# First layer's softmax scaling moved from VectorE to GpSimd, with new orders of steps and new PSUM banks

### What does this kernel compute?

```python
def _gat_heads(x, adj, W, a):
    O = W.shape[-1]
    Wh = jnp.einsum('bnf,hfo->bhno', x, W)
    f1 = jnp.einsum('bhno,ho->bhn', Wh, a[:, :O])
    f2 = jnp.einsum('bhno,ho->bhn', Wh, a[:, O:])
    e = f1[:, :, :, None] + f2[:, :, None, :]
    e = jnp.where(e > 0, e, LEAKY_ALPHA * e)
    e = jnp.where(adj[None, None] > 0, e, NEG_INF)
    attn = jax.nn.softmax(e, axis=-1)
    return jnp.einsum('bhnm,bhmo->bhno', attn, Wh)
...
    h = jax.nn.elu(_gat_heads(enc_inputs, adj, W_heads, a_heads))
    h = jnp.transpose(h, (0, 2, 1, 3)).reshape(B, N, -1)
    out = _gat_heads(h, adj, W_out[None], a_out[None])[:, 0]
    out = jax.nn.elu(out)
    ffn = jnp.maximum(out @ w1 + b1, 0.0) @ w2 + b2
...
    x = _layernorm(x + _L0_gnn_ref(x, adj, ...), axis=-1)
    x = _layernorm(x + _L1_gnn_ref(x, adj, ...), axis=-1)
```

### What was edited?

The reciprocal stays on VectorE as `recip1`. The multiplication becomes GpSimd's `normalise1`, which waits for the semaphore of the reciprocal. The tables of all four engines get other places, and most results another bank.

```diff
     "vector": [
...
-        ("normalise1", (16, 19, 21, 28, 37, 46, 58, 73)),
+        ("recip1", (15, 19, 21, 28, 38, 45, 57, 73)),
...
-        ("x1", (117, 124, 155, 159, 189, 191, 209, 219)),
+        ("x1", (114, 132, 151, 156, 182, 186, 216, 218)),
...
     "gpsimd": [
...
-        ("em_loa", (12, 16, 19, 22, 26, 30, 37, 38)),
...
-        ("em_lob", (14, 18, 20, 23, 28, 35, 41, 42)),
...
+        ("normalise1", (6, 8, 11, 16, 22, 24, 28, 39)),
+        ("wo_lo", (7, 9, 12, 13)),
+        ("em_lob", (14, 21, 23, 30, 33, 40, 46, 51)),
+        ("em_loa", (15, 17, 20, 26, 31, 37, 44, 50)),
...
-            def normalise1(g):
-                b = g % R_E1
+            def recip1(g):
                 dve.wait_ge(s_e1, g + 1)
                 V.reciprocal(r1[g][:, :], sum1[g][:, :]).then_inc(s_r1, 1)
-                dve.wait_ge(s_r1, g + 1)
-                V.tensor_tensor(e1[b][:, :, :], e1[b][:, :, :], per_head(r1[g][:, :]), ALU.mult).then_inc(s_p1, 1)
...
+            def normalise1(g):
+                b = g % R_E1
+                pool.wait_ge(s_r1, g + 1)
+                P.tensor_tensor(e1[b][:, :, :], e1[b][:, :, :], per_head(r1[g][:, :]), ALU.mult).then_inc(s_p1, 1)
```

More of the change, by code:

```diff
@@ L12 @@
         ("warm", (0,)),
-        ("features0", (1, 3, 5, 19, 24, 26, 36, 80)),
-        ("spread_a", (2, 4, 6, 8)),
[3 rows of a table removed]
-        ("colsum", (21,)),
-        ("project_bv", (23,)),
[3 rows of a table removed]
-        ("features_out_a", (39, 43, 55, 64, 75, 87, 95, 100)),
-        ("features_out_b", (41, 48, 60, 71, 77, 91, 102, 105)),
[3 rows of a table removed]
[L28 to L33, removed]
[6 rows of a table removed]
-        ("out_projection", (155, 170, 173, 182, 186, 193, 197, 198)),
+        ("features0", (1, 2, 4, 12, 27, 32, 40, 63)),
+        ("spread_a", (3, 5, 7, 9)),
[3 rows of a table added]
+        ("colsum", (19,)),
+        ("project_bv", (21,)),
[3 rows of a table added]
+        ("features_out_a", (41, 45, 51, 61, 73, 84, 100, 107)),
+        ("features_out_b", (43, 50, 55, 70, 78, 87, 104, 110)),
[3 rows of a table added]
+        ("transpose_gat", (71, 79, 88, 99, 108, 111, 132, 133)),
+        ("ffn_up", (75, 83, 94, 103, 112, 114, 136, 138)),
+        ("ffn_down", (80, 91, 98, 106, 116, 118, 142, 144)),
+        ("transpose_x1", (109, 115, 122, 124, 140, 143, 159, 162)),
+        ("queries", (119, 131, 149, 166)),
+        ("keys", (120, 130, 151, 168)),
[6 rows of a table added]
+        ("out_projection", (157, 173, 176, 181, 186, 191, 197, 198)),
     ],
     "vector": [
-        ("x_lo", (0, 3)),
-        ("a_split", (1,)),
+        ("a_split", (0,)),
+        ("x_lo", (1, 3)),
         ("w_lo0", (2,)),
@@ L49 @@
         ("masks", (10,)),
[3 rows of a table removed]
[L53 to L59, removed]
[21 rows of a table removed]
-        ("at_norm", (208, 222, 232, 238, 249, 263, 270, 272)),
[4 rows of a table removed]
-        ("final_norm", (254, 258, 261, 269, 274, 285, 286, 287)),
+        ("masks_late", (11,)),
[3 rows of a table added]
@@ L87 @@
+        ("bias_bo", (18,)),
+        ("elu1b", (22, 26, 35, 58, 59, 70, 76, 108)),
+        ("elu1a", (23, 27, 31, 42, 55, 65, 87, 106)),
+        ("attn_hi", (29, 36, 53)),
+        ("wo_out", (33, 40, 50, 67, 75, 88, 117, 130)),
+        ("wo_fold", (34, 47, 56, 68, 85, 90, 124, 134)),
[21 rows of a table added]
+        ("at_norm", (208, 221, 234, 242, 253, 262, 271, 273)),
[4 rows of a table added]
+        ("final_norm", (252, 257, 264, 267, 275, 285, 286, 287)),
     ],
     "scalar": [
-        ("x_hi", (0, 1, 3, 4, 16, 27, 29, 50)),
-        ("w_hi", (2, 5, 6)),
@@ L91 @@
-        ("wh_out0", (7, 8, 11, 25, 40, 46, 58, 96)),
-        ("wh_out1", (9, 10, 12, 17, 37, 65, 72, 95)),
-        ("wo_hi", (13, 14, 30, 38)),
[3 rows of a table removed]
[L97 to L111, removed]
[4 rows of a table removed]
-        ("rb_out", (152, 164, 172, 178, 185, 191, 198, 199)),
+        ("w_hi", (0, 4, 6)),
@@ new lines @@
+        ("x_hi", (1, 2, 3, 7, 24, 25, 26, 51)),
+        ("wh_out0", (5, 9, 10, 18, 42, 52, 62, 97)),
+        ("wh_out1", (8, 11, 12, 13, 39, 63, 71, 107)),
+        ("wo_hi", (14, 15, 16, 19)),
[3 rows of a table added]
+        ("colsum_out", (30,)),
+        ("p1t_out", (32, 36, 43, 55, 66, 77, 84, 105)),
+        ("exp_hb", (37, 45, 57, 70, 74, 86, 95, 113)),
+        ("exp_ha", (38, 46, 48, 61, 73, 85, 100, 112)),
+        ("em_hib", (40, 54, 64, 78, 81, 96, 101, 116)),
+        ("em_hia", (41, 50, 56, 67, 82, 91, 106, 119)),
@@ new lines @@
+        ("exp2", (68, 80, 87, 99, 108, 115, 128, 130)),
+        ("p2t_out", (76, 83, 94, 104, 111, 117, 132, 135)),
+        ("exp_gat", (79, 90, 98, 109, 118, 121, 137, 138)),
+        ("gt_out", (88, 93, 103, 114, 123, 124, 143, 144)),
+        ("hidden_out", (92, 102, 110, 120, 125, 126, 147, 149)),
+        ("x1t_hi_out", (122, 127, 133, 136, 150, 153, 166, 170)),
+        ("q_out", (129, 142, 159, 176)),
+        ("k_out", (131, 141, 161, 177)),
+        ("v_out", (134, 139, 146, 162, 167, 173, 190, 197)),
[4 rows of a table added]
@@ L117 @@
+        ("rb_out", (157, 164, 175, 178, 186, 191, 198, 199)),
     ],
     "gpsimd": [
-        ("x_lo_rest", (0, 1, 4, 6, 9, 17)),
-        ("w_lo2", (2,)),
+        ("x_lo_rest", (0, 2, 4, 5, 10, 18)),
+        ("w_lo2", (1,)),
         ("wout_sum", (3,)),
-        ("wo_lo", (5, 7, 8, 11)),
-        ("attn_lo", (10, 27, 33)),
-        ("em_loa", (12, 16, 19, 22, 26, 30, 37, 38)),
-        ("x_beta", (13, 15, 21, 24, 25, 34, 36, 58)),
-        ("em_lob", (14, 18, 20, 23, 28, 35, 41, 42)),
[6 rows of a table removed]
+        ("normalise1", (6, 8, 11, 16, 22, 24, 28, 39)),
@@ L133 @@
+        ("wo_lo", (7, 9, 12, 13)),
+        ("em_lob", (14, 21, 23, 30, 33, 40, 46, 51)),
+        ("em_loa", (15, 17, 20, 26, 31, 37, 44, 50)),
+        ("attn_lo", (19, 25, 36)),
+        ("x_beta", (27, 29, 32, 34, 38, 42, 62, 64)),
[6 rows of a table added]
     ],
@@ L136 @@
 BANKS = {
[11 rows of a table removed]
-    "gat": (1, 2, 5, 2, 5, 0, 0, 1),
-    "gt": (0, 2, 1, 0, 3, 2, 0, 3),
-    "hid": (0, 3, 0, 1, 5, 5, 2, 1),
[14 rows of a table removed]
-    "bvo": (4,),
-    "cs": (2,),
[11 rows of a table added]
+    "gat": (4, 3, 4, 6, 0, 1, 1, 0),
+    "gt": (1, 0, 1, 1, 0, 0, 0, 1),
+    "hid": (7, 7, 7, 1, 1, 0, 3, 4),
[14 rows of a table added]
+    "bvo": (0,),
+    "cs": (1,),
 }
@@ L1154, in _ @@
                 "masks_late": masks_late, "fold_heads": fold_heads, "fold_split": fold_split, "wo_fold": wo_fold,
-                "bias_bo": bias_bo, "attn_hi": attn_hi, "mask1": mask1, "max1": max1, "normalise1": normalise1,
+                "bias_bo": bias_bo, "attn_hi": attn_hi, "mask1": mask1, "max1": max1, "recip1": recip1,
                 "elu1a": lambda g: elu1(g, 0), "elu1b": lambda g: elu1(g, 1),
@@ L1244, in _ @@
                 "spread_r3": spread_r3,
-                "x_lo_rest": x_low, "w_lo2": lambda _: w_low(2), "attn_lo": attn_lo, "wout_sum": sum_w_out,
+                "x_lo_rest": x_low, "w_lo2": lambda _: w_low(2), "attn_lo": attn_lo, "normalise1": normalise1, "wout_sum": sum_w_out,
                 "em_loa": lambda g: em_low(g, 0), "em_lob": lambda g: em_low(g, 1), "wo_lo": w_out_low, "x_beta": x_beta, "gat_b2": gat_plus_b2, "x1_bo": x1_plus_bo,
```

### What does the profiler show before the change?

How to read it: one execution, slowest core, us unless ns; L and a number is a source line. 1 busy time by engine, 2 the same in 40 slices (tenths; PEclk the granted TensorE clock), 3 DMA queues, 4 the chain that set the end, 5 groups by cost and what they waited for, 6 DMA issues and landing times.

```text
span 163.5 us, 4870 instructions; the slowest of 8 cores (161.4 to 163.5 us)
## 1 busy us (share of the span) xinstructions
PE 151.1 (92%) x1224; PEld 131.8 (81%) x1224; DVE 128.3 (78%) x386; ACT 124.2 (76%) x426; POOL 75.8 (46%) x93
## 2 busy tenths in 40 slices
PE   5997999999999999999999989999999799999960
PEld 2445998999999989989998978988988679789640
DVE  1459409767789795979899899899989989598693
ACT  4244599999999999794856336559999999999900
POOL 0043491676853086772769643266331122253413
PEclk9998699999999999999999999999999999999998
DMA  4899993000000000000000000000000000001112
GB/s 62 229 309 329 289 301 129 0 0 4 2 0 4 2 0 2 6 0 0 4 2 0 0 6 0 2 4 0 0 6 2 0 4 2 6 0 36 66 64 98
DMA packets 4210, 8.05 MB, mean 49 GB/s; under 512 B 468, under 2 KB 2772, under 8 KB 3928
## 3 DMA queue, kind: packets, MB, share of 16 engines
q1 hardware_dynamic: 4128, 7.74, 15.6%
q10 hardware_dynamic: 56, 0.01, 0.0%
HBM read 6.70 MB, written 1.05 MB: 47 GB/s over the span
## 4 chain that ended last, share of the span: by engine, by line
PE 65%; issue 11%; DVE 9%; ACT 6%; DMA 4%; SPq 1%; DVEq 1%; POOLq 0%; POOL 0%; ACTq 0%
PE psum L533 6%; PE psum L578 5%; PE psum L503 5%; DMA e_all<-w_heads 4%; PE psum L504 4%; PE psum L657 4%; PE psum L505 4%; PE psum L586 3%; PE psum L648 3%; PE psum L685 3%; PE psum L544 3%; PE psum L514 2%; PE psum L545 2%; PE psum L546 2%; ACT e_all L848 2%
## 5 line engine op out<-in xcount | busy, mean ns | idle before, releaser
L1194 POOL TENSOR_TENSOR em_lo<-em_all,em_hi 128x512 fp32r<-128x512 f32 x16 | 21.7, 1360 | 15.7 <-ACT em_hi L763 15.7
L1240 POOL TENSOR_TENSOR rstd<-ve,neg_half 128x1 f32<-128x1 f32 x24 | 14.6, 610 | 28.6 <-DVE ve L1056 28.6
L848 ACT ACTIVATE e_all<-e_all,nb 128x128 f32<-128x128 f32 x64 | 24.9, 402 | 0.0
L544 PE MATMUL psum<-wout_hi,em_lo 128*128 128x256 f32 x64 | 19.7, 307 | 0.1
L545 PE MATMUL psum<-wout_lo,em_hi 128*128 128x256 f32 x64 | 18.0, 282 | 0.0
L546 PE MATMUL psum<-wout_hi,em_hi 128*128 128x256 f32 x64 | 18.0, 282 | 0.0
L721 ACT ACTIVATE wh<-psum,one 128x344 f32<-128x344 f32 (+1 forms) x24 | 13.6, 602 | 5.4 <-PE psum L505 5.2
L533 PE MATMUL psum<-p1t,wh 128*128 128x128 f32 x128 | 16.8, 278 | 0.5 <-DVE em_all L1012 0.3
L503 PE MATMUL psum<-w_hi,xt_lo 128*128 128x344 f32 x44 | 16.4, 374 | 0.3 <-DVE p3t_all L947 0.2
L533 PEld LDWEIGHTS psum<-p1t,wh 128*128 128x128 f32 x128 | 15.4, 191 | 1.4 <-issue 1.3
L504 PE MATMUL psum<-w_lo,xt_hi 128*128 128x344 f32 x44 | 14.7, 334 | 0.0
(11 more groups left out here) (150 smaller groups left out, 478.8 us busy)
## 6 DMA issues: line engine op xcount, KB each, us to landing
x_all<-w_out SPq DMA_DIRECT2D x1, 1024.0 KB, 10.8
xn<-x SPq DMA_DIRECT2D x1, 1024.0 KB, 15.2
out<-fin SPq DMA_DIRECT2D x8, 128.0 KB, 1.7
ffn_w<-w_ffn SPq DMA_DIRECT2D x1, 768.0 KB, 11.5
tail<-w_attn SPq DMA_DIRECT2D x3, 256.0 KB, 14.3
e_all<-w_heads SPq DMA_DIRECT2D x2, 344.0 KB, 6.2
xt<-x_t SPq DMA_DIRECT2D x1, 512.0 KB, 7.8
e_all<-w_heads SPq DMA_DIRECT2D x1, 336.0 KB, 7.9
```

What stands on the lines that cost most here:

```text
L544: mm(dst, lo, wout_hi[:, t, :], start=(t == 0), stop=False)
L848: last = activation(e3[g % R_E3][:, i, :], e3[g % R_E3][:, i, :], ACT.Exp, bias=nb3[g][:, i:i + 1], accum_out=sum3[g][:, head:head + 1])
L1194: P.tensor_tensor(em_lo[g % R_EL][:, part, :], em[g % R_EM][:, part, :], em_hi[g % R_EL][:, part, :].bitcast(fp32), ALU.subtract).then_inc ...
L1240: P.tensor_tensor(rstd[i][g][:, :], ve[i][g][:, :], neg_half[:, :], ALU.pow).then_inc(s_rstd[i], 1)
```

### What were the times without the change?

| what | before |
|---|---|
| median of 3 runs | 165.27 us (164.23 to 167.06) |
| the profiled execution: time, span | 165.0 us, 163.5 us |
| spans of the 8 cores | 161.4 to 163.5 us |
| TensorE (PE) busy | 151.1 us, 92% |
| weight loads (PEld) busy | 131.8 us, 81% |
| VectorE (DVE) busy | 128.3 us, 78% |
| ScalarE (ACT) busy | 124.2 us, 76% |
| GpSimd (POOL) busy | 75.8 us, 46% |
| chain of waits | PE 65%, issue 11%, DVE 9%, ACT 6%, DMA 4% |

### What was predicted before the run?

TensorE was taken to set the pace from about 5 to 156 us, with VectorE handing it work late at 80 to 100 us. 165.3 - 1.9 = 163.4 us, range 160.2 to 167.0 us.

### Did it help?

Slower: a run takes 1.5% more time than it did.

| | before | after |
|---|---|---|
| median | 164.88 us (4 runs, 164.23 to 167.06) | 167.24 us (4 runs, 167.18 to 167.64) |
| ratio, 95% interval | 1 | 1.0154 (1.011 to 1.0198) |
| spans of the cores in the profiled execution | 161.4 to 163.5 us | 164.6 to 166.1 us |

The kernel became 1.5% slower. By this measure the kernel before takes 162.1 to 162.6 us on three chips, and the kernel after 165.4 us.

The account below looks back on a forecast made before the run.

Parts of the forecast that it names:

- The step that failed: VectorE, ahead of the stretches where it is 92% busy: a third of the freed 5.6 us, 1.9 us, is gained.
- The second part of that step: New order on the engines: counted only as a gain, 1.9 us, by what it draws forward of VectorE's freed time.
- 5.6 us leave VectorE: VectorE, first half: eight multiplications of 703 ns go, 5.6 us, and only the reciprocals of 173 ns stay.
- slower VectorE operations beside a busier GpSimd: VectorE: with its idle time, takes up the rest of the 5.6 us beyond the 1.9 us gained; no separate size.
- GpSimd's price and room: GpSimd, first half: 1360 ns per multiplication, about 10.9 us; fits 9.3 us free at 40-60 us, 7.1 at 60-80.
- The named way to the other side: TensorE's second projection: low halves queue behind GpSimd multiplications, four waits lose 5.4 us, giving 168.8 us; over 2% slower: 0.16.

### Why was the prediction wrong?

It said 163.4 us, a little faster, with 167.0 us as the upper end; 167.24 us was measured, 1.5% slower (1.1 to 2.0%).

**The step that failed: that the new order draws a third of the 5.6 us forward, a gain of 1.9 us.** The prediction took the stretches from 80 us on, in which VectorE is busy for 92%, as limited by VectorE, and valued the time taken off it at a third. When VectorE's multiplication was cut from 128x512 to 128x4 in the old kernel, 4.2 us in all, with the orders and banks as they were, VectorE's busy time fell by 3.5 us (124.8 against 128.3) and the span by 0.3 us (ratio 0.9983, 0.9956 to 1.001). The work removed lay ahead of those stretches (the last multiplication begins at 74 us), and taking it off gained next to nothing behind them. A high busy share some way behind the work that is removed doesn't make that work valuable.

**The second part of that step was mis-stated in sign: the new tables did not harvest, they cost.** With the move alone, in the tables and banks of before, the kernel took 166.05 us (ratio 1.0062, 1.0016 to 1.0109; span +0.8 us). With the new tables and banks it takes 167.24 us (span about +3.2 us). So the main cause of the measured outcome is the new orders and banks: about 2.4 of the 3.2 us of span, and 1.5 of 2.5 us by the times. They need the move (with the multiplication back on VectorE they take 173.28 us), but with it they are still longer than the old ones were without it. The prediction had no term for them except a gain. Orders and banks were changed together, so how much of this is the banks is not shown. That an order fits an assignment of work doesn't say that it is as short as another order for another assignment.

**"5.6 us leave VectorE": they did not, on balance.** VectorE was busy for 129.2 us, before for 128.3. The 5.6 us came back as held time, the time by which VectorE instructions exceed their usual duration: operations that work on SBUF waited for GpSimd's instruction to end, 1.38 us for a clamp of 0.28 us. Held time rose from 8.0 us before to 11.6 us with the move alone in the old tables and 13.7 us after. In the new tables the rise is there without the move: with the multiplication put back on VectorE and GpSimd as little busy as before (77.7 us), held time was still about 14 us, 12 of them outside the multiplications. The prediction named "slower VectorE operations beside a busier GpSimd" only as a place where some of the gain goes; it was as large as the whole. What it costs was measured by cutting it, with low halves that were filled with zeros and not computed, and a form of the clamp that is not held: 2.7 us less in the old kernel gave 1.5 us, 5.5 us less in the new one 2.1 us. At the lower of these rates, 0.4, the 3.6 us more of the move alone are worth 1.4 us, which with the 0.3 us gained leaves 1.1, near the 0.8 us measured; and the 5.7 us more of the kernel after are worth some 2 us, so a part of what the new tables cost is held time too. Both are upper estimates, since the fills are also shorter on GpSimd than the subtractions. It is not all: cut to 8.2 us, the level of the old kernel, the new one still has a span 1.2 us above the old.

**GpSimd's price and room were about right.** The prediction took 1360 ns from the neighbouring subtraction; the multiplication took 1076 ns, 8.6 us in all in place of 10.9. It fitted: seven of the eight began 0.14 us behind their reciprocal, six of them on a GpSimd that had been idle.

**The named way to the other side** gave 168.8 us by low halves queued behind multiplications. The time came out 1.6 us below it, but for other reasons: none of the 16 subtractions started right behind a multiplication (the three that follow one in GpSimd's order came 0.7 to 1.2 us later, when ScalarE had the high half ready), and TensorE has no wait for one of these low halves in the profile.

**Still open:** which places in the new tables cost the rest. TensorE does 1.0 us less work than before between 45 and 60 us, and 1.45 us less between 135 and 150 us, where the chain of waits turned from TensorE alone to 46% ScalarE exponentials, with one stop of TensorE of 1.1 us before the second layer's scores of graph 6 (the old order had one of 1.0 us before those of graph 4). What of that stretch's order causes the loss was not tried by itself, nor was GpSimd's multiplication cut in place in the new tables. Three waits for banks were: with those results in other banks the time stayed (167.51 us). Two kernels that joined the early part of one set of tables with the late part of the other at 115 us were 2.1 and 3.3 us longer than the kernel whose early part they had; the joint itself costs, and they settled nothing.

### What carries over to other kernels?

Before work is moved off an engine, cut that work in place and time it: here 4.2 us less on VectorE gave 0.3 us, so a move could hardly have earned much in those orders. Price a move from VectorE to GpSimd with both sides of it, since GpSimd can hold VectorE operations on SBUF for the whole of its instruction, and which ones it meets depends on the orders; look at the minimum, the median and the maximum of a line, not at its mean, to see it in a profile made before. And when a change brings new static orders with it, time the move in the old orders first: the two had effects of different size here, and a busy TensorE (151.1 and 151.8 us) didn't tell them apart.

### What did the runs show of the hardware?

- A VectorE instruction that reads and writes SBUF can be held by a GpSimd instruction that was there first, and then ends a fixed time behind it, 0.15 us for the clamp and 0.54 us for the mask addition: the clamp of 0.28 us took up to 1.38 us, the mask addition of 0.69 us up to 1.62 us, and the conversion of the 128x128 int32 mask 2.44 us on six cores and 0.22 us on the other two of the same execution.
- The clamp with an accumulator output took 0.41 us and 0.08 us to read the accumulator, in place of 0.28 us, and was not held in that form.
- GpSimd took 1.04 us for a 128x512 multiplication by a broadcast column, 1.26 to 1.29 us for most 128x512 subtractions of two full inputs, and 0.53 us for a fill of that size.
- Matmul busy time says little of TensorE's progress. The page "Trainium Kernel Development and Optimization" of the Trainium skill, section "Performance Expectations", calls it a bad metric because matmuls are pipelined. The runs agree: it was 151.1 us before and 151.8 us after, while the work, counted as matmuls times their distance in a run without gaps, was 135.4 us in both, so that some 16 us of the busy time are no progress.
